# First attention's keys by halves of the heads, scored in between; layer 2's score tiles as two row-half products

## The diff under test

Part one, the first stage. The 26 (tile, half) key products are ordered by half of the heads: all 13 tiles of the first half, then those of the second. Only the first 15 run before the score loop; the other 11 run inside it, one after each of the score tiles 0 to 10. The variances, roots and their refinement are made for each half by itself, the second's at steps 11 and 12 of the loop. The query work moves to earlier places among the keys. The squares' buffer moves to the end of the probabilities' room. ScalarE's table is loaded at the start. The key weights come in three pieces (512, 512 and 1024 columns instead of 1024 and 1024), and the third is fetched behind the query weights. The sums over the ternary weights of a later layer, on ScalarE, move from steps 8 to 10 of the loop to steps 15, 18 and 21, their total from step 12 to 22.

Part two, layer 2. A score tile's product is split in two, 64 rows of the array and 256 columns each; step i of the loop issues the first half of tile i and then the second half of tile i - 1.

```diff
--- before.py
+++ after.py
@@ -120,7 +120,7 @@
 
     def fetch(self, number):
         for name, _, _ in self.packs:
-            if self.fetch_at[name] == number and name not in ("first", "keys"):
+            if self.fetch_at[name] == number and name not in ("first", "keys", "L0x_q"):
                 for n in range(len(self.sem[name])):
                     self.fetch_piece(name, n)
 
@@ -279,7 +279,13 @@
                     pe.wait_ge(S["kept"] if self.kind != "rms" else S["scaled"], i - 2)
                     if self.kind != "rms" and i - 3 >= self.MAX_OF_BANK:
                         pe.wait_ge(S["maxed"], i - 2)
-                score(i).then_inc(S["scored"], 1)
+                if self.kind != "dca":
+                    score(i).then_inc(S["scored"], 1)
+                else:
+                    score(i, 0).then_inc(S["half_scored"], 1)
+            if self.kind == "dca" and 1 <= i <= self.NI:
+                pe.wait_ge(S["half_scored"], i)
+                score(i - 1, 1).then_inc(S["scored"], 1)
             for j in self.tiles_at(self.VALUE, i):
                 pe.wait_ge(S["exped"], j + 1)
                 value(j).then_inc(S["valued"], 1)
@@ -586,9 +592,15 @@
             norm = Norm(nc, M, S, 3)
 
             C = Columns(nc, M, W, S, ctx, "rms", 1.0)
-            q, sq, root, ksq = (C.early(n, P, GROUPS, width) for n, width in ((0, COLS), (2, COLS), (4, COLS), (6, HALF)))
+            q, sq, root, ksq = (C.early(n, P, GROUPS, width) for n, width in ((0, COLS), (2, COLS), (4, COLS), (22, HALF)))
             out = HeadsOut(nc, M, W, S, ctx, "L0x_o", wv, wo, u)
-            halves = [(t, half) for t in range(C.NT) for half in range(2)]
+
+            def of_group(x, g):
+                return x[:, :, g * HG:(g + 1) * HG]
+
+            halves = [(t, half) for half in range(2) for t in range(C.NT)]
+            BESIDE = len(halves) - C.NT + 2
+            beside = range(len(halves) - BESIDE)
 
             @block.tensor
             def _(pe):
@@ -599,6 +611,11 @@
                         pe.wait_ge(S["key_squared"], n - 1)
                     for j in range(2):
                         at = half * HALF + j * BANK
+                        if t == 0:
+                            if half == 0:
+                                W.wait_piece(pe, "keys", j)
+                            elif j == 0:
+                                W.wait_piece(pe, "keys", 2)
                         last = nc.tensor.matmul(M.bank[KEY_BANKS[n % 2] + j][0:hi - lo, :], M.ctxT[:, lo:hi], wk[:, at:at + BANK],
                                                 start=True, stop=True)
                     last.then_inc(S["key_product"], 1)
@@ -632,14 +649,19 @@
                                                 q[:, g, h * SEQ:(h + 1) * SEQ], start=True, stop=True)
                     last.then_inc(S["folded"], 1)
 
-                between = {7: lambda: norm.turn(pe), 9: lambda: project(0), 11: lambda: project(1), 13: lambda: sum_squares(0),
-                           14: lambda: sum_squares(1), 16: lambda: fold(0), 17: lambda: spread_factors(0), 18: lambda: fold(1),
-                           19: lambda: spread_factors(1)}
+                def sum_both():
+                    sum_squares(0)
+                    sum_squares(1)
+
+                def spread_and_fold():
+                    spread_factors(0)
+                    fold(1)
+
+                between = {4: lambda: norm.turn(pe), 6: lambda: project(0), 8: lambda: project(1), 10: sum_both, 11: lambda: fold(0),
+                           12: spread_and_fold, 13: lambda: spread_factors(1)}
                 W.wait_piece(pe, "first", 0)
                 pe.wait_ge(S["ready"], 1)
-                for n in range(len(halves)):
-                    if n < 2:
-                        W.wait_piece(pe, "keys", n)
+                for n in range(BESIDE):
                     if halves[n] == (FIRST_TILES, 0):
                         W.wait_piece(pe, "first", 1)
                     project_keys(n)
@@ -648,18 +670,19 @@
 
                 def score(i):
                     g, t, lo, hi, m = C.at(i)
-                    if t == 0:
-                        pe.wait_ge(S["QT_ready"], 2)
+                    if i < GROUPS:
+                        pe.wait_ge(S["QT_ready"], i + 1)
                     return nc.tensor.matmul(M.bank[i % 3][0:m, :], M.ctxT[:, lo:hi], QT[:, g, :], start=True, stop=True)
 
                 def value(j):
                     g, t, lo, hi, m = C.at(j)
                     if j == 0:
                         W.wait(pe, "rows")
-                        pe.wait_ge(S["key_squared"], len(halves))
                     return nc.tensor.matmul(M.bank[C.VALUES[g]], M.rows[0:m, t, :], C.probs[0:m, j, :], start=t == 0, stop=t == C.NT - 1)
 
-                C.tensor(pe, score, value, {**out.between(pe, C), T.TOTALS_AT: lambda: T.totals(pe, S, C.SPREAD[0]),
+                C.tensor(pe, score, value, {**out.between(pe, C), **{i: partial(project_keys, BESIDE + i) for i in beside},
+                                            C.TURN_AT[0] - 1: lambda: pe.wait_ge(S["key_squared"], len(halves)),
+                                            T.TOTALS_AT: lambda: T.totals(pe, S, C.SPREAD[1]),
                                             T.TOTALS_AT + 2: lambda: pe.wait_ge(S["w_level"], 1)})
                 out.tensor(pe)
 
@@ -681,21 +704,28 @@
                     act.wait_ge(S["factor_spread"], g + 1)
                     nc.scalar.copy(root[:, g, :], M.bank[2 + g]).then_inc(S["factor_kept"], 1)
 
+                def key_roots(g):
+                    act.wait_ge(S["key_var_ready"], g + 1)
+                    nc.scalar.activation(of_group(rk, g), of_group(var, g), ACT.Ln).then_inc(S["logged"], 1)
+                    act.wait_ge(S["logged"], g + 1)
+                    nc.scalar.activation(of_group(rk, g), of_group(rk, g), ACT.Exp, bias=0.0, scale=-0.5).then_inc(S["key_rooted"], 1)
+
+                def first_roots():
+                    keep_factors(0)
+                    key_roots(0)
+
                 act.wait_ge(S["ready"], 1)
-                between = {8: lambda: norm.keep(act), 10: lambda: square(0), 12: lambda: square(1), 19: lambda: keep_factors(0),
-                           21: lambda: keep_factors(1)}
-                for n in range(len(halves)):
+                nc.scalar.preload_act_table_set("natural_log_exp_and_others")
+                between = {5: lambda: norm.keep(act), 7: lambda: square(0), 9: lambda: square(1), 13: first_roots,
+                           14: lambda: keep_factors(1)}
+                for n in range(BESIDE):
                     square_keys(n)
                     if n in between:
                         between[n]()
-                nc.scalar.preload_act_table_set("natural_log_exp_and_others")
-                act.wait_ge(S["key_var_ready"], 1)
-                nc.scalar.activation(rk[:, :, :], var[:, :, :], ACT.Ln).then_inc(S["logged"], 1)
-                act.wait_ge(S["logged"], 1)
-                nc.scalar.activation(rk[:, :, :], rk[:, :, :], ACT.Exp, bias=0.0, scale=-0.5).then_inc(S["key_rooted"], 1)
                 C.scalar(act, lambda g: u[:, g * COLS:(g + 1) * COLS],
-                         {**out.copies(act, C), **{T.SUMS_AT + i: partial(T.sums, act, S, i) for i in range(3)},
-                          T.TOTALS_AT + 1: lambda: T.levels(act, S, C.SPREAD[0])})
+                         {**out.copies(act, C), **{i: partial(square_keys, BESIDE + i) for i in beside}, len(beside) + 1: lambda: key_roots(1),
+                          **{at: partial(T.sums, act, S, i) for i, at in enumerate(T.SUMS_AT)},
+                          T.TOTALS_AT + 1: lambda: T.levels(act, S, C.SPREAD[1])})
 
             @block.vector
             def _(dve):
@@ -730,24 +760,38 @@
                 dve.wait_ge(M.tokens_in, 16)
                 nc.vector.tensor_copy(M.ident16[:, :], M.ident[:, :])
                 norm.vector(dve)
-                between = {12: lambda: gained(0), 13: lambda: gained(1), 15: keep_squares, 20: lambda: scale_queries(0),
-                           22: lambda: scale_queries(1)}
-                for n in range(len(halves)):
+                def variances(g):
+                    dve.wait_ge(S["key_summed"], C.NT * (g + 1))
+                    nc.vector.tensor_scalar(of_group(var, g), of_group(var, g), 1.0 / HD, 1e-5, ALU.mult, ALU.add).then_inc(S["key_var_ready"], 1)
+
+                def refined(g):
+                    dve.wait_ge(S["key_var_ready"], g + 1)
+                    dve.wait_ge(S["key_rooted"], g + 1)
+                    v, y, t = of_group(var, g), of_group(rk, g), of_group(aid, g)
+                    step(nc.vector.scalar_tensor_tensor(t, v, -0.5, y, ALU.mult, ALU.mult))
+                    step(nc.vector.tensor_tensor(t, t, y, ALU.mult))
+                    step(nc.vector.scalar_tensor_tensor(y, t, 1.5, y, ALU.add, ALU.mult))
+
+                def hide():
+                    dve.wait_ge(M.mask_in, 16)
```

(48 more changed lines are left out.)

## The program it belongs to

```python
def _L0_xattn_ref(hidden_states, encoder_hidden_states, Wq, Wk, Wv, Wo, gq, gk):
    EPS = 1e-05
    def rmsnorm(x, g, eps=EPS):
        var = jnp.mean(jnp.square(x), axis=-1, keepdims=True)
        return x * jax.lax.rsqrt(var + eps) * g
    ...                                    # 16 heads of 128
    q = rmsnorm(q, gq)
    k = rmsnorm(k, gk)
    scores = jnp.einsum('bqhd,bkhd->bhqk', q, k) * scale
    attn = jax.nn.softmax(scores, axis=-1)
    out = jnp.einsum('bhqk,bkhd->bqhd', attn, v)
    return out.reshape(B, Sq, H * D) @ Wo

def _L2_xattn_ref(x, y, ...):              # 16 heads of 16; 1585 main rows and the last 16
    ...
    q = _ln((x @ Wq + bq).reshape(b, s1, H, HD), qn_w, qn_b)
    k = _ln(kv[..., :HD], kn_w, kn_b)
    ctx = _attn(qT, k.transpose(0, 2, 1, 3), v.transpose(0, 2, 1, 3))
    ctx_dca = _attn(qT, k_dca..., v_dca...)
    return (ctx + ctx_dca) @ Wo + bo
```

## The kernel as it stood

| what | us |
| --- | --- |
| median of 2 runs (range) | 560.19 (559.69 to 560.70) |
| the profiled execution: its own time | 561.5 |
| the profiled execution: span of its slowest core | 560.2 |
| spans of the eight cores | 549.7 to 560.2 |
| busy on the slowest core: PE / DVE / ACT / POOL | 455.5 / 351.6 / 215.3 / 114.4 |
| mean granted TensorE clock of the eight cores | 0.880 to 0.890 |

### One profiled run, no edit

How to read it: one execution, slowest core, us unless ns; L and a number is a source line. 1 busy time by engine, 2 the same in 40 slices (tenths; PEclk the granted TensorE clock), 3 DMA queues, 4 the chain that set the end, 5 groups by cost and what they waited for, 6 DMA issues and landing times. The chain is left out here.

```text
span 560.2 us, 6211 instructions; the slowest of 8 cores (549.7 to 560.2 us)
## 1 busy us (share of the span) xinstructions
PE 455.5 (81%) x2052; PEld 232.2 (41%) x2052; DVE 351.6 (63%) x680; ACT 215.3 (38%) x373; POOL 114.4 (20%) x99
## 2 busy tenths in 40 slices
PE   3999978879677786999989258986746699996975
PEld 1375523335444342544644033435522244453452
DVE  1635688986655622698877875897633149872442
ACT  0634524344121111677335335685211057751101
POOL 0001000685020000049400001082220002870000
PEclk9999988989896888999999557999557699998987
DMA  8990060000197698100043000000402640002930
GB/s 222 322 326 22 1 228 0 0 0 1 37 318 274 205 293 317 78 1 1 0 186 125 1 0 1 0 2 2 187 0 64 229 202 0 1 1 83 336 157 5
DMA packets 6223, 59.26 MB, mean 106 GB/s; under 512 B 1904, under 2 KB 2096, under 8 KB 2992
## 3 DMA queue, kind: packets, MB, share of 16 engines
q1 hardware_dynamic: 5056, 58.74, 30.8%
q10 hardware_dynamic: 1136, 0.13, 0.1%
HBM read 58.74 MB, written 0.13 MB: 105 GB/s over the span
## 5 line engine op out<-in xcount | busy, mean ns | idle before, releaser
L353 POOL TENSOR_TENSOR sums<-sums,weights 128x512 f32<-128x512 f32 (+2 forms) x62 | 85.4, 1377 | 10.8 <-ACT weights L334 4.0
L371 DVE TENSOR_TENSOR weights<-weights,psum 128x512 f32<-128x512 f32 (+2 forms) x104 | 66.9, 676 | 2.5 <-PE psum L270 2.5
L602 PE MATMUL psum<-weights 128*128 128x512 f32 (+1 forms) x104 | 48.9, 617 | 10.0 <-DMA weights<-w_keys 9.3
L340 ACT COPY weights<-psum 128x512 f32<-128x512 f32 (+2 forms) x78 | 45.2, 580 | 23.6 <-PE psum L844 11.9
L530 PE MATMUL psum<-weights 128*128 128x512 f32 (+1 forms) x104 | 48.4, 594 | 0.0
L708 DVE TENSOR_REDUCE key_var<-weights 128x8 f32<-128x1024 f32 (+1 forms) x26 | 31.6, 1218 | 25.3 <-ACT weights L674 25.3
L526 PE MATMUL psum<-QT,weights 128*128 128x512 f32 (+1 forms) x104 | 47.3, 592 | 0.0
L162 POOL TENSOR_TENSOR ln_rstd<-ln_var,power 64x1 f32<-64x1 f32 x11 | 6.0, 541 | 198.7 <-DVE ln_var L184 198.7
L334 ACT ACTIVATE weights<-weights 128x512 f32<-128x512 f32 (+2 forms) x52 | 31.7, 630 | 27.4 <-DVE weights L371 26.5
L334 ACT ACTIVATE weights<-weights,hidden 128x512 f32<-128x512 f32 (+1 forms) x52 | 35.6, 718 | 10.4 <-DVE weights L371 9.6
L674 ACT ACTIVATE weights<-psum 128x1024 f32<-128x1024 f32 (+1 forms) x26 | 26.5, 1023 | 29.0 <-PE psum L602 28.9
(11 more groups left out here) (433 smaller groups left out, 720.9 us busy)
## 6 DMA issues: line engine op xcount, KB each, us to landing
weights<-w_L_q SPq DMA_DIRECT2D x2, 2560.0 KB, 15.8
weights<-w_L_o SPq DMA_DIRECT2D x2, 2560.0 KB, 20.0
weights<-w_L0f_down SPq DMA_DIRECT2D x1, 3328.0 KB, 14.5
weights<-w_L0f_gate SPq DMA_DIRECT2D x1, 3264.0 KB, 21.0
weights<-w_L0f_up SPq DMA_DIRECT2D x1, 3264.0 KB, 29.5
weights<-w_L0x_q SPq DMA_DIRECT2D x1, 3072.0 KB, 18.6
weights<-w_L0x_o SPq DMA_DIRECT2D x1, 3072.0 KB, 29.2
weights<-w_L1f_w SPq DMA_DIRECT2D x1, 3072.0 KB, 13.4
```

The costliest lines, as they stand in the source:

```text
L340: nc.scalar.copy(self.probs[0:m, i, :], self.score_bank(i, m)).then_inc(S["kept"], 1)
L353: tensor_tensor(total[0:m, :], before, self.probs[0:m, j, :], ALU.add).then_inc(done, 1)
L371: nc.vector.tensor_tensor(x, x, M.bank[self.SPREAD[g]][0:m, :], ALU.subtract).then_inc(S["shifted"], 1)
L602: last = nc.tensor.matmul(M.bank[KEY_BANKS[n % 2] + j][0:hi - lo, :], M.ctxT[:, lo:hi], wk[:, at:at + BANK], start=True, stop=True)
```

## Measured

Change in run time: +0.74%.

| | us |
| --- | --- |
| median after (before, on the same chips) | 566.69 (561.75) |
| ratio to before, 95% interval | 1.0074 [1.0055, 1.0094] |
| the profiled execution after: its own time, span of its slowest core | 562.94, 560.8 |
| spans of the eight cores after | 551.0 to 560.8 |

The account below looks back on a forecast made before the run. TensorE was taken to bound the first stage before its score loop, VectorE inside it and later in layer 2. First stage -5, late weights +1.5, layer 2 -2: -5.5 us, giving 554.5 us, 80% between 549 and 560.

Parts of the forecast that it names:

- The row halves overlap, VectorE then bounds the tiles, 2 us less in layer 2.: Layer 2's score tiles: if the two row halves overlap, 13 tiles become bound by VectorE, 2 us less.
- and nothing later: Layer 2 after those 13 tiles: no further gain, since VectorE already rules there.
- The price of a tile in that forecast: Layer 2: six tiles took TensorE 6.12 us, against VectorE's maxima of 0.77 us each.
- The first phase loses 19.4 us and products start 2 us sooner: Before the first stage's score loop: 11 key products at 1.77 us leave; smaller first weights and early table start products sooner.
- 1.4 us come back in the loop for each of the 11 products.: First stage's score loop: each key product moved in adds 1.4 us, 15.4 us in all.
- The second set of roots, priced at 1 us: First stage: the second set of roots and its refinement adds about 1 us.
- The late weights of a later layer, on which ScalarE waits ahead of the exponentials, cost 1.5 us.: First stage: weights come about 8 us later, their sums can hold the value products; charged 1.5 us.
- The rival to the forecast: Both stages: halves don't overlap, each paying fill and semaphore; late weights stall exponentials 8 us; 564 us, no separate chance given.

## Review

### Why the prediction was wrong

The forecast was 5.5 us less (3.5 in the first stage, 2 in layer 2); some 4 us more were measured. The main cause is in layer 2's attention over the context. There the change splits the product of each score tile into two halves of 64 rows and issues the second half a step later, behind the first half of the next tile, so that each tile is complete one step later. This delay alone, at the same granted clock of TensorE (1.00 or, at its lower level, 0.50 of full speed), made the stage 63.1 us instead of 58.9; running the two halves at the same time gave 1.7 us of it back. The layer 2 part of the change by itself made the kernel 0.46% slower [0.21, 0.71], 2.6 us, and that stage 62.0 us instead of 59.6.

- **"The row halves overlap, VectorE then bounds the tiles, 2 us less in layer 2."** The overlap was right: four matmul records of 256 columns took 0.70 us on row halves and 1.10 us on all rows, and the stage 61.4 and 63.1 us, on cores that have their first score 10.6 us after its start. The Trainium skill says in "TensorE: Matmul & The Clock Gate", section "Why this matters for your kernels", that products over few rows run at the same time when they lie in different row groups, which it tells of slices of 32 rows; the trace agrees for halves of 64. The step that failed is "and nothing later": it priced the products and put the order in which the change issues them at nothing. With that order and all 128 rows, so with no overlap, the kernel took 565.62 us (ratio 1.0076 [1.0053, 1.0100]); with the same two products in one step it took 562.24 us (1.0013 [0.9991, 1.0035]) and the stage 59.8 us, as before. The two differ in the delay and in a wait of TensorE for its own first half, which ends none of its idle time in the trace. So the split costs nothing that shows, the delay some 4 us of the stage, and the overlap gives 1.7 of them back.
- **Where the delay costs.** All rows with the delay against all rows without it, both with the same course of the clock: VectorE's first maximum comes 0.8 us later (14.19 after the stage's start, against 13.35); at the first group's maximum it is 1.8 us in all (29.6 against 27.8); from there to the first subtraction another 1.4 us (3.5 against 2.1), because the next tile is completed only behind TensorE's wait for that maximum; and 0.9 us in the rest of the stage. With the row halves the first and third of these are 0.4 and 1.2 us. When the tiles of that place were closed in their own step, 0.7 us came back there and nothing at the stage's end.
- **What the clock took from the overlap.** With the row halves TensorE was busy for 7.8 of the 10 us from 24 to 34 us after the stage's start, with all rows in the same order for 9.4. The granted clock then fell to 0.50 once more with the row halves, 34 to 47 us into the stage, on seven of eight cores, and with all rows on none. The one core that was spared, busy for 7.8 of 10 us too, took 60.7 us where the others with the same entry took 61.3 to 61.5. The lower clock at the first scores also lasted until 17 us after the start, and not 13.8; before the change one core had this too, and took 60.3 us where the others took 58.8 to 58.9. By these single cores some 2 of the 2.5 us between 58.9 and 61.4 go with the clock (an estimate: 60.3 - 58.9 and 61.4 - 60.7), and 0.4 are what the delay costs beyond the gain of the overlap at an equal clock. No run separates the two.
- **The price of a tile in that forecast** was read from six tiles in 6.12 us, a stretch with a mean granted clock of 0.88. On a core with a clock of 1.00 six tiles took 5.42 us, 0.90 each against 0.77 of a maximum, so 13 tiles could give 1.7 us at the most (an estimate), somewhat less than the 2 forecast.
- **"The first phase loses 19.4 us and products start 2 us sooner"**, since 11 key products leave the stretch ahead of the score loop. With the first stage's part of the change alone the first scaled score tile came 18.4 us sooner (56.84 against 75.28, means over the cores), not 21.4. The products started 1.4 us sooner (7.55 against 8.93), but cores that started at 5.4 to 5.8 us had their first tile no sooner than those at 8.7. With the query work closer to the loop, TensorE had a hole of 2.96 us right ahead of the first score, and on most cores that score ran at the lower clock, 2.08 us where later ones take 1.02. How the 3 us divide between these wasn't tried.
- **"1.4 us come back in the loop for each of the 11 products."** It was 1.49: from the first to the twelfth scaled tile 30.74 us passed, before 14.33. A step with a key product in it is bound by TensorE at 2.58 us, near the forecast, and costs 1.25 us more than the 1.33 of before; the first such step took 4.6 us in the mean (3.7 to 5.4). At this point of the loop 2.0 us were left of the gain, where the sum had 6.0. The second set of roots, priced at 1 us, took 0.7.
- **"The late weights of a later layer, on which ScalarE waits ahead of the exponentials, cost 1.5 us."** The right mechanism, mis-sized. They were used 14 us later, not 8 (97.2 against 83.2 us), since they are fetched when the last key product is done, and this waits for the loop's slow steps. On the mean of the cores they cost about 1.2 us, but the landing differs from core to core (94.2 to 99.0), the granted clock fell behind TensorE's wait, for twice as long on the three cores that ended last, and the stage ended at 141.5 on the first core and at 149.5 on the last, while the slowest core is what is timed. With the sums over these weights moved four steps on, past the landing, the kernel with the first stage's part alone took 560.90 us instead of 563.44, the clock fell on none of the eight cores there, and no core's first stage ended later than 146.0 us.
- **The rival to the forecast, 564 us because the halves don't overlap and pay their own fill, and because the late weights stall the exponentials.** Its size came near (566.69), but partly by luck: its first reason was wrong (they overlap, and the split costs nothing that shows); its second was part of the first stage's loss.

What stays open: the first stage's part alone lies at +0.31% with an interval that touches zero, so its share in the 4 us (about 1.7) isn't certain. In its profiled execution the first stage was no longer in the mean (145.3 us, before 145.6), but layer 2's stage, with its code unchanged, was 1.2 us longer, as six of eight cores entered it at a lower clock. With the late weights out of the way it was a draw, 0.9984 [0.9955, 1.0013], although its first stage was 1.5 us shorter in the mean. And the overlap without the delay, say with the two halves of a tile in different banks, wasn't run, so what it would give is not shown.

### What to carry to other kernels

When a change lets two pieces of work overlap, ask in what order it issues them and when each result is complete: a tile that is finished one step later is late at the waits that follow in the same loop, and the bounding engine pays there (here some 4 us over 26 tiles), however short the products became. Look at the granted clock as well: with less work on TensorE it fell here, and that took part of the gain. The Trainium skill says in "TensorEngine Tiling (Array Packing)", section "PSUM Bottleneck", that tiling speeds up TensorE and not the emptying of PSUM. The trace agrees: with the row halves a copy out of PSUM still takes 0.59 us and a maximum 0.69. Work moved into a loop also moves what is triggered by its end, here a fetch; compute when that lands on the slowest core, and keep its first use away from an engine that feeds the critical path.

### What the runs showed of the hardware

The same stage of the same program takes 58.9 or 61.2 us on different cores of one execution, by the clock with which it is entered. Before the change, the first 10 us of layer 2's stage on core 1 and on core 3 (the last columns are granted clock, DMA share and GB/s):

```profile
324.19:334.19 10.00, 7.44 (x36) 5.00 (x36) 5.44 (x20) 7.55 (x15) 0.62 (x2) 0.82 0.00 0
```

```profile
329.12:339.12 10.00, 8.84 (x32) 5.94 (x32) 5.23 (x19) 6.04 (x11) 0.54 (x1) 0.50 0.00 0
```

The first score comes at 10.6 and at 12.6 us, and nothing later makes up for it. Equal entry is not all: core 6 has its first score at 10.6 us too, and takes 60.3 us. It is still at the lower clock from 13.8 us after the stage's start, when core 1 no longer is. Core 1, then core 6:

```profile
338.00:341.00 3.00, 3.00 (x10) 1.47 (x10) 1.79 (x4) 1.29 (x3) 0.00 (x0) 1.00 0.00 0
```

```profile
344.30:347.30 3.00, 3.00 (x7) 1.55 (x7) 1.43 (x3) 0.59 (x1) 0.00 (x0) 0.50 0.00 0
```

So cores must be compared at equal entry and with the same course of the clock: with the first stage changed alone, layer 2's stage took 60.8 us in the mean instead of 59.6 with its code unchanged, as more cores entered it slowly. The difference between two cores, 2.3 us, is about as large as what the change of layer 2 did to the stage, 2.5 us.
